# Flamingo block with slot attention and a routed FFN: reordered start-up, a later GpSimd square, and a last scatter that doesn't accumulate

## What was changed

Start: of the folded weights of the second pair, the first half's product is made one step later (behind the first broadcast of the token scales) and the other two behind the first slot products; banks and the order of ScalarE's copies follow. The high parts of the second pair are moved after the first attention rows. Three slot products (z gate, first half of the contraction) move from ahead of the column sums to behind the broadcast. VectorE's small bias operations move ahead of the token sums. GpSimd's low part of the second pair's weights waits for `v_recd` instead of `v_dia2`, and GpSimd's square of group 2 waits for the second `v_recd`. The high parts of groups 6 and 7 are made by ScalarE instead of VectorE. End: for the last expert GpSimd gathers the rows of `out` into `got`, VectorE adds them with the bias, and the scatter writes without accumulating.

```diff
-            small_banks = (side[:, 1, :], down[:, 0, :], down[:, 1, :], side[:, 0, :])
-            vw_bank = (1, 2, 3, 0)
+            small_banks = (side[:, 1, :], down[:, 0, :], down[:, 1, :], side[:, 0, :], gate_x)
+            vw_bank = (1, 3, 3, 4)
...
-                sp.wait_ge(a_own, 2)
-                move_rows(vw_hi, vw_own[1][:, :].bitcast(F32), 1)
...
                     if s == 0:
+                        sp.wait_ge(a_own, 2)
+                        move_rows(vw_hi, vw_own[1][:, :].bitcast(F32), 1)
                         sp.wait_ge(p_own, 2)
                         move_rows(vw_lo, vw_f[1], 1)
...
                     if pair == 1:
-                        pool.wait_ge(v_dia2, 1)
+                        pool.wait_ge(v_recd, 1)
...
                         pool.wait_ge(s_ss, run - 1)
+                        if run == G + 2:
+                            pool.wait_ge(v_recd, 2)
                         multiply(g)
...
+                    if not more:
+                        pool.wait_ge(t_xt, e + 1)
+                        pool.wait_ge(v_wt, e + 1)
+                        pool.wait_ge(p_out, e + 1)
+                        for j in range(BLK):
+                            pool.indirect_dma_start(got[:, j, 0:D], None, out,
+                                                    bass.IndirectOffsetOnAxis(idx_out[:, j:j + 1], 0)).then_inc(g_in_, 16)
...
-                        pool.indirect_dma_start(out, bass.IndirectOffsetOnAxis(idx_out[:, j:j + 1], 0), y[:, j, :],
-                                                None, compute_op=ALU.add).then_inc(g_add, 16)
+                        if more:
+                            pool.indirect_dma_start(out, bass.IndirectOffsetOnAxis(idx_out[:, j:j + 1], 0), y[:, j, :],
+                                                    None, compute_op=ALU.add).then_inc(g_add, 16)
+                        else:
+                            pool.indirect_dma_start(out, bass.IndirectOffsetOnAxis(idx_out[:, j:j + 1], 0), y[:, j, :],
+                                                    None).then_inc(g_add, 16)
...
-                        if "first" in parts:
+                        if "second" in parts:
                             pe.wait_ge(a_z, u + 1)
-                            from_slots(gate_z, 2 + c, False, range(1))
-                        if "second" in parts:
-                            from_slots(gate_z, 2 + c, False, range(1, KC))
+                            from_slots(gate_z, 2 + c, False)
...
                 value_weights(0)
-                value_weights(1)
...
                 spread_rms(0, 0)
-                value_weights(2)
-                spread_rms(0, 1)
+                value_weights(1)
...
-                pe.wait_ge(e_w, 5)
+                pe.wait_ge(e_w, 4)
                 scores(0, 0, (2, 4), True, (0,))
+                spread_rms(0, 1)
                 scores(0, 0, (2, 4), True, (1,))
-                pe.wait_ge(a_rms, 2)
-                value_weights(3)
                 pe.sem_inc(s_ss, G)
                 pe.wait_ge(p_wlo, B + 2)
                 gru_unit(0, 0, 0, 0, None, ("first",))
-                pe.wait_ge(e_w, 7)
+                pe.wait_ge(e_w, 5)
+                value_weights(2)
+                value_weights(3)
                 column_sums(0)
...
+                def late_high(g):
+
+                    sl = slice(g * GROUP, (g + 1) * GROUP)
+                    act.wait_ge(s_s0, g + 1)
+                    act.wait_ge(s_hi, g)
+                    nc.scalar.activation(slots_hi[:, :, sl], slots[:, :, sl], ACT.Copy).then_inc(s_hi, 1)
...
                 value_weights(0)
-                value_weights(1)
-                copy_rms(0, 0, True)
                 first_high(1)
                 first_high(3)
+                copy_rms(0, 0, True)
                 copy_rms(0, 1, True)
+                value_weights(1)
                 own_weights(0)
+                exponentials(0)
                 value_weights(2)
                 value_weights(3)
-                exponentials(0)
...
-                gru_unit(0, 0, 1, 0, lambda: first_slots(6), (lambda: copy_rms(1, 0), lambda: first_slots(7)))
+                gru_unit(0, 0, 1, 0, lambda: first_slots(6), (lambda: late_high(6), lambda: copy_rms(1, 0),
+                                                              lambda: first_slots(7), lambda: late_high(7)))
...
-                    nc.vector.tensor_copy(slots_hi[:, :, sl], slots[:, :, sl]).then_inc(s_hi, 1)
+                    if g < G1 + 2:
+                        nc.vector.tensor_copy(slots_hi[:, :, sl], slots[:, :, sl]).then_inc(s_hi, 1)
...
-                    nc.vector.tensor_scalar(y[:, j, :], b_down[:, E - 1, :], weight[:, j, :], None, ALU.mult)\
-                        .then_inc(k_out, 1)
+                        dve.wait_ge(g_in_, 16 * BLK * (E + 1))
+                    nc.vector.scalar_tensor_tensor(y[:, j, :], b_down[:, E - 1, :], weight[:, j, :], got[:, j, 0:D],
+                                                   ALU.mult, ALU.add).then_inc(k_out, 1)
...
-                    if FE - BLK <= m < FE:
-                        last_bias(m - (FE - BLK))
+                    if m == FE + 1:
+                        last_bias(0)
+                        last_bias(1)
+                    if m == FE + LAG + 1:
+                        last_bias(2)
+                        last_bias(3)
```

More of the change, by code:

```diff
@@ L860, in gru_unit, with from_slots @@
                         pe.wait_ge(s_lo, it * G + pair * GPP + g4 + 1)
-                    def from_slots(out, f, stop, ks=range(KC)):
-                        n = ks[0] * 3
-                        for k in ks:
+                    def from_slots(out, f, stop):
+                        n = 0
+                        for k in range(KC):
                             for w, s in ((whh_hi, slots_hi), (whh_hi, slots_lo), (whh_lo, slots_hi)):
@@ L1995, in _ @@
                 maximum_of_halves()
[L1996 to L2001, removed]
                 st.add(nc.vector.tensor_tensor(half_b_rz[:, :], vecs[:, 0:4], vecs[:, 6:10], ALU.add))
                 st.add(nc.vector.tensor_copy(b_xn[:, :], vecs[:, 4:6]))
-                first_stats(range(NT + 15, NT + 16))
-                attention_half(0, 0)
                 st.add(nc.vector.tensor_scalar(half_b_hn[:, :], vecs[:, 10:12], 0.5, None, ALU.mult))
+                first_stats(range(NT + 5, NT + 8))
                 st.wait()
                 nc.vector.tensor_scalar(half_b_rz[:, :], half_b_rz[:, :], 0.5, None, ALU.mult).then_inc(v_bias, 1)
+                token_sum(0)
+                first_stats(range(NT + 8, NT + 13))
+                csum_reciprocal(0)
+                first_stats(range(NT + 13, NT + 14))
+                spread_reciprocal(0)
+                first_stats(range(NT + 14, NT + 16))
+                attention_half(0, 0)
                 attention_half(0, 1)
```

## What the kernel has to compute

```python
x = x + tanh(g_xattn) * slot_attention(layernorm(x), ctx)   # 4096 "slots", 3 iterations
x = x + tanh(g_ffn)   * moe(layernorm(x))                   # 16 experts, 512 tokens each

# slot_attention: Pn = rmsnorm(ctx); k = Pn @ Wk.T; v = Pn @ Wv.T
for _ in range(3):
    q = rmsnorm(slots) @ Wq.T
    attn = softmax(q @ k.T * SCALE, axis=slots)
    attn = attn / (attn.sum(-1) + EPS)                       # over context rows
    slots = gru_cell(attn @ v, slots)                        # wih, whh: 768 x 256

# moe: scores = sigmoid(h @ gate_w.T); each expert takes its top 512 of 4096 tokens
eo = (silu(xin @ gw.T + gb) * (xin @ up_w.T + up_b)) @ down_w.T + down_b
out = zeros.at[topk_ids].add(eo * score) + shared_ffn(h)
```

## Baseline

| what | value |
|---|---|
| median of 3 runs | 1108.83 us (1107.21 to 1109.24) |
| profiled execution | 1108.25 us, span 1106.5 us |
| TensorE busy | 1079.6 us (98%) |
| VectorE, ScalarE, GpSimd busy | 778.8, 546.2, 341.7 us |
| mean granted TensorE clock | 0.994 |
| chain that ended last | PE 92%, DVE 5%, DMA 1%, issue 1%, ACT 1% |

### Profiler output for the unedited kernel

The page is one execution under the profiler, slowest core; times in us unless marked ns, Lnnn a source line. Parts: engine busy times, 40 slices in busy tenths (PEclk is TensorE's granted clock), DMA queues, the critical chain, the costliest instruction groups (busy, mean ns, idle before and its releaser), DMA issues.

```text
span 1106.5 us, 17708 instructions
## 1 busy us (share of the span) xinstructions
PE 1079.6 (98%) x6087; PEld 930.8 (84%) x6087; DVE 778.8 (70%) x1504; ACT 546.2 (49%) x830; POOL 341.7 (31%) x352
## 2 busy tenths in 40 slices
PE   6899999999999999999999999999999999999996
PEld 4687888888888778888888888988889888888896
DVE  7888687878789877787556666566665666656663
ACT  4455545454447843333555554455454544545442
POOL 6123444444205100000214233343333433324332
PEclk9899999999999999999999999999999999999999
DMA  7601010101226441212663443544434445344421
GB/s 247 153 1 34 6 38 1 39 1 39 79 78 192 149 129 20 38 20 40 194 192 94 134 115 119 148 99 130 132 104 147 107 125 144 92 143 123 111 35 20
DMA packets 61323, 105.39 MB, mean 95 GB/s; under 512 B 12128, under 2 KB 50272, under 8 KB 56928
## 3 DMA queue, kind: packets, MB, share of 16 engines
q1 hardware_dynamic: 43904, 82.78, 23.4%
q0 software_dynamic: 16512, 21.50, 12.0%
q10 hardware_dynamic: 864, 0.55, 0.2%
HBM read 74.11 MB, written 21.27 MB: 86 GB/s over the span
## 4 chain that ended last, share of the span: by engine, by line
PE 92%; DVE 5%; issue 1%; DMA 1%; ACT 1%; POOL 0%; SPq 0%; DVEq 0%
PE wide L1313 30%; PE wide L867 16%; PE down L1327 16%; PE wide L1162 8%; PE down L1174 4%; PE down L935 3%; PE wide L874 3%; PE wide L876 3%; PE wide L1359 2%; PE side L1299 1%; PE side L1146 1%; PE side L305 1%; PE side L959 1%; PE down L1373 1%; DVE stats L1896 1%
## 5 line engine op out<-in xcount | busy, mean ns | idle before, releaser
L2310 DVE SCALAR_TENSOR_TENSOR hid<-wide,b_up,silu 128x512 f32<-128x512 f32 x120 | 90.1, 751 | 161.4 <-PE wide L1313 154.9
L1313 PE MATMUL wide<-xt_hi,w_hi 128*128 128x512 f32 x480 | 188.4, 392 | 0.0
L1313 PE MATMUL wide<-xt_lo,w_hi 128*128 128x512 f32 x480 | 187.8, 391 | 0.0
L1313 PE MATMUL wide<-xt_hi,w_lo 128*128 128x512 f32 x480 | 186.9, 389 | 0.0
L838 POOL DMA_INDIRECT out_tokens<-y,idx_out x64 | 111.4, 1741 | 220.1 <-DVE y L2291 175.0
L1690 ACT ACTIVATE silu<-wide,b_gate 128x512 f32<-128x512 f32 x120 | 82.1, 684 | 143.7 <-PE wide L1313 143.7
L1327 PE MATMUL down<-w_hi,hid_hi 128*128 128x256 f32 x480 | 136.5, 284 | 0.0
L1327 PE MATMUL down<-w_lo,hid_hi 128*128 128x256 f32 x480 | 135.7, 283 | 0.0
L1327 PE MATMUL down<-w_hi,hid_lo 128*128 128x256 f32 x480 | 135.7, 283 | 0.0
L1699 ACT ACTIVATE hid_hi<-hid 128x512 fp32r<-128x512 f32 x120 | 76.0, 633 | 100.2 <-DVE hid L2310 100.2
L2261 DVE TENSOR_TENSOR w_lo<-raw,w_hi 128x768 fp32r<-128x768 f32 x128 | 121.4, 949 | 2.5 <-ACT w_hi L1664 2.5
(11 more groups left out here) (329 smaller groups left out, 2266.9 us busy)
## 6 DMA issues: line engine op xcount, KB each, us to landing
raw<-in_w_expert SPq DMA_DIRECT2D x32, 1536.0 KB, 6.8
x_raw<-in_x SPq DMA_DIRECT2D x16, 256.0 KB, 6.8
out_tokens<-slots SPq DMA_DIRECT2D x16, 256.0 KB, 3.8
token_rows<-work SPq DMA_DIRECT2D x8, 512.0 KB, 3.0
out_tokens<-y POOLq DMA_DIRECT2D x8, 512.0 KB, 6.0
attn<-rms_c SPq DMA_DIRECT2D x24, 128.0 KB, 2.3
attn<-expo SPq DMA_DIRECT2D x22, 128.0 KB, 2.3
x_first<-in_x SPq DMA_DIRECT2D x8, 256.0 KB, 3.2
```

The lines of the kernel that those rows point to most:

```text
L1313: last = nc.tensor.matmul(bank[:, f % 2, :], w[f // HALF_F][:, f % HALF_F, (c + k) * P:(c + k + 1) * P], x_[:, k, :], start=(m == 1), stop ...
L2310: nc.vector.scalar_tensor_tensor(hid[:, f % 2, :], eup[:, f % 2, :], b_up[:, bass.ds(e, 1), f:f + 1].rearrange("p a b -> p (a b)"), silu[: ...
```

## A guess before measuring

The prediction saw the program's end as a serial tail behind TensorE. Tail -2.0, square -0.8 and copies +0.3 summed to -2.5 on 1108.8: 1106.2 us, range 1103.8 to 1108.4.

## Timing with the edit

The kernel needs nearly the same time, 0.28% less.

The changed kernel took 1105.22 us in the median of 7 runs (1103.66 to 1105.74); the kernel before, run beside it and counted together with its first runs, 1107.21 us (1106.72 to 1109.24, 7 runs). The ratio is 0.9972, with a 95% interval of 0.9963 to 0.9982: 3.1 us less by the ratio, 2.0 by the medians. The profiled execution took 1105.48 us with a span of 1103.7 us, against 1108.25 and 1106.5.

What follows compares the result with a forecast made beforehand.

Steps and rivals of the forecast that it cites:

- the last scatter doesn't accumulate: Serial tail at the program's end: plain last scatters save issue and landing time, counted as 2.0 us less.
- The 2.4 us: Most the tail could lose: 2 x 0.59 us of issue and about 1.2 us of landing.
- The rows gathered ahead: Last expert: four new gathers run ten microseconds earlier on idle GpSimd; hidden work in flight should absorb their landing.
- GpSimd's square behind the reciprocals: First iteration: the new wait ends the overlap with VectorE's CAST, so the broadcast comes earlier; counted as 0.8 us less.
- TensorE's wait at the broadcast: First iteration: TensorE waited from about 100.6 to 101.46; no more than that 0.8 us could be gained.
- Moving two high-part copies to ScalarE: Costs ScalarE about 2 us where TensorE is packed, may delay it up to 0.5 us; counted as 0.3 us lost.
- The order of the start: Start: three slot products move behind the broadcast; scores start up to 0.5 us earlier in exchange; counted as zero.
- twelve slot products behind the broadcast: Start: at 0.43 us apiece they need 5.1 us, filling and slightly overrunning TensorE's wait for the attention rows.

## Review

### Why the prediction was right

The prediction was 1106.2 us, 2.5 us less than before, with most of it at the end of the program. The time came out at 1105.22 us, 2.0 less by the medians and 3.1 by the ratio 0.9972 (0.9963 to 0.9982). Stretches below are cut in one profiled execution of each kernel at common marks: TensorE's first product with the attention rows (48.36 us before), its first product for the scores of the second pass (71.49) and of the third (117.48), and the start of the last two scatters' issue (1098.02).

**Main cause: the last scatter doesn't accumulate.** The prediction gave it 2.0 us: 2 x 0.59 us of issue and the rest, 0.8 us, of landing. The two last issues fell from 1.54 to 0.97 us each, 1.14 us together. From the start of its issue the last scatter took 3.8 us to land before and 2.4 after, so the landing gave 0.8 us beyond its issue, as forecast. But the span ended 2.8 us after that landing before and 3.1 after it now, and the trace doesn't show what it waits for there. From the start of the last two issues to the end of the span the gain is 1.68 us (8.48 and 6.80). With this change alone the kernel took 1106.12 us against 1107.54 beside it, and that stretch was 6.80 us; with it alone taken out of the changed kernel it was 8.57. The mechanism held, and the term was over-sized by what came after the landing. The 2.4 us that the prediction named as the most to be had counted the second issue twice, as the time to landing begins with the issue. The rows gathered ahead cost nothing: the last was issued at 1079.73, VectorE waited 0.16 us for them at 1082.62, and TensorE's last expert ran on without a gap from it.

**GpSimd's square behind the reciprocals** was given 0.8 us. The stretch from the second to the third scores is 0.5 us shorter with the wait than without, both on the old kernel (45.48 against 45.99) and on the new (45.11 against 45.62); in the time of the old kernel nothing is seen (1107.55 against 1107.54, with 1.0 us to either side). The mechanism held, since VectorE's CAST of the reciprocals fell from 1.60 to 0.17 us, but it was over-sized, for two reasons. TensorE's wait at the broadcast, taken for 0.8 us, was 0.69; and the square, put later, lies over VectorE's next step, which takes 1.85 to 2.22 us where 0.69 is its time elsewhere, so 0.17 us of the wait stayed with this change alone.

**Moving two high-part copies to ScalarE** was given as a loss of 0.3 us, and this step had the wrong sign. It gained 0.4 us: with the copies back on VectorE the stretch from the second to the third scores takes 45.50 instead of 45.11 us. ScalarE had the time: at 68.42 it still waited 0.19 us for VectorE before its next tanh. VectorE was done sooner, so GpSimd's first square started 1.22 us before the second scores instead of 0.16, and GpSimd's work no longer met VectorE's gate step (`pre<-tr,hb`) 12.2 us after them (0.69 us instead of 1.06). The 0.5 and this 0.4 make the 0.88 us that the stretch lost.

**The order of the start** was given as zero. In the time nothing else is seen: with the old order put back into the changed kernel it is 1105.9 us, ratio 0.9975 (0.9966 to 0.9984), against 0.9972; but up to about 1 us either way would be hidden. The traces suggest that it costs something when the clock falls. From VectorE's last gathering of the first statistics to the first product with attention rows it took 34.1 to 34.8 us in the four executions of the old order. Of the four with the new order it took 34.0 us in the one in which TensorE kept full clock between 24 and 28 us, and 35.5 to 35.7 in the three in which it didn't. One reason given for the zero also failed there: twelve slot products behind the broadcast were to take 5.1 us and overrun the wait for the attention rows. In the changed kernel's trace they took 3.8 us (43.57 to 47.36), because the granted clock was 0.50 up to 45.4 us and 1.00 after, and TensorE then waited 1.15 us for the attention rows. With only the tail undone, the clock rose late, its twelve came 0.43 us apart from 42.17 on, and TensorE went into the attention rows at 47.15 without a wait.

**Left out of the sum: VectorE's bias steps.** From the first attention product to the second scores the changed kernel takes 22.59 instead of 23.13 us. Before, a small bias step of 0.44 us sat between the two halves of the attention rows, and TensorE later waited 0.43 us before it wrote `down` again, which ScalarE, working behind VectorE, had copied out at 64.61. After, ScalarE's copy ended at 64.22 and the wait is 0.04 us. The two rows of before:

```profile
44.04 0.44 DVE L2006 TENSOR_SCALAR half_b_hn<-vecs 128x2 f32<-128x2 f32 x1
64.72 1.07 PE L1024 MATMUL down<-ident,x_raw 128*128 128x128 f32 x8 [0.43 <-issue]
```

VectorE is half a microsecond earlier from 46 us on (its aggregation starts at 46.09 instead of 46.64). The copies on ScalarE, the square's wait and the tail are not the cause: with each of them put back alone the stretch stayed at 22.48 to 22.58 us. That leaves the bias steps and the order of the start, and no run separates their shares: with the old order put back the stretch was 24.12 us, at half clock for its first 3.7.

**The total owes something to luck.** Given and found, in us less: tail 2.0 and 1.7, square 0.8 and 0.5, copies -0.3 and 0.4, bias steps or start 0 and 0.5, all other stretches 0 and -0.3. The sums, 2.5 and 2.8, are closer than most of their terms. The base moved too: 1108.8 was a median of three runs, and seven gave 1107.21, from which 2.5 less would have been 1104.7.

**How far the overlap is shown.** GpSimd's operations that read SBUF stretch VectorE's steps. The CAST ended with the square: the square at 97.36 and the CAST at 97.39 us in the changed kernel without the wait. The Trainium skill, SBUF — State Buffer, section "Who interferes with whom", says that VectorE and GpSimd share a pair of SBUF ports as an exclusive lock, that a cast can run in a mode that takes the pair for the whole instruction, and that a VectorE instruction with two SBUF inputs contends with a GpSimd instruction that reads SBUF. The traces agree: the CAST went from 1.60 to 0.17 us when the square was moved away, and the gate step, with two SBUF inputs, from 1.06 to 0.69.

### What to carry to other kernels

When an accumulating indirect DMA is the last thing on the path, gather its target rows while the engines are still busy, add them in a step that exists anyway, and write plainly: here that gave 0.57 us for each issue of 128 rows of 1 KB and 0.8 us of landing, of which 0.3 us was lost again before the end of the span. When a short VectorE step takes many times its usual time, as the CAST did here (1.60 for 0.17 us), look at GpSimd's timeline beside it, and reckon that moving the GpSimd operation moves the collision too, unless it lands where VectorE waits anyway. Cut a trace at shared marks before believing a difference of 0.2%: two of the five pieces repeated to about 0.1 us where the whole run spread by 2 us. The pieces that hold a change of TensorE's clock don't repeat so.

### What the runs showed of the hardware that I had not expected

Executions of much the same instruction stream get TensorE's two clock levels at different places. The changed order of the start leaves TensorE idle for most of 22 to 24 us (busy 0.31 us of 2 in the changed kernel). After it the granted clock fell to the lower level (1.2 GHz): 0.73 from 24 to 26 and 0.50 from 26 to 28 us, and the scores began 15.65 us after VectorE's second `BATCH_NORM_AGGREGATE`, its last gathering of the first statistics (28.61 against 12.96). With only the tail undone, the same order was busy 0.14 us there, the clock stayed at 1.00 (2.4 GHz), and the scores began 14.01 us after them (27.13 against 13.12). The difference is 1.6 us. Of the four profiled executions with the changed order three fell to the lower level between 24 and 25 us; the four with the old order all kept full clock from 24 to 28 us, though the kernel before had the lower level from 20 to 24 (0.57). TensorE in windows of the run that stayed up:

```profile
22.00:24.00 2.00, 0.14 (x1) 1.00 0.01 2
24.00:26.00 2.00, 1.93 (x17) 1.00 0.00 0
26.00:28.00 2.00, 2.00 (x9) 1.00 0.00 0
```

Around the attention wait it is the same: the level rose at 45.4 us in the changed kernel, at 47.7 in the kernel before, and only at 51.1 and 51.5 in two others (the square's wait alone on the old kernel, and the old order of the start in the changed one), whose stretch from the first attention product to the second scores was 24.2 and 24.1 us instead of 22.5 to 23.1.
